# A graph network on one core: the next batch's first norm, transposes and four projection chunks moved into the second attention's tail

**Profile.** The page is one execution under the profiler, slowest core; times in us unless marked ns, Lnnn a source line. Parts: engine busy times, 40 slices in busy tenths (PEclk is TensorE's granted clock), DMA queues, the critical chain, the costliest instruction groups (busy, mean ns, idle before and its releaser), DMA issues.

```text
span 5674.8 us, 140472 instructions
## 1 busy us (share of the span) xinstructions
PE 4972.6 (88%) x58048; PEld 3872.3 (68%) x58048; DVE 4784.7 (84%) x9620; ACT 3642.3 (64%) x5809; POOL 486.6 (9%) x538
## 2 busy tenths in 40 slices
PE   7979799797997979979799797988979889798897
PEld 5767677676776767767677676776767767677676
DVE  7788887888978889788898888988889887887878
ACT  5657666576665766656666566765667656676665
POOL 0010100101001010010100101001010010100100
PEclk9989899898998989989899898998989989899998
DMA  2110121101111011120111201112011120111200
GB/s 75 39 38 17 39 53 39 38 17 45 47 39 42 13 53 39 39 46 9 53 39 39 50 5 53 39 39 53 2 54 39 39 53 2 53 39 39 53 18 23
DMA packets 124972, 213.98 MB, mean 38 GB/s; under 512 B 23088, under 2 KB 58544, under 8 KB 124336
## 3 DMA queue, kind: packets, MB, share of 16 engines
q1 hardware_dynamic: 104064, 170.47, 10.0%
q0 software_dynamic: 18432, 33.56, 3.4%
q10 hardware_dynamic: 1840, 0.96, 0.1%
HBM read 154.05 MB, written 17.30 MB: 30 GB/s over the span
## 4 chain that ended last, share of the span: by engine, by line
PE 75%; DVE 18%; issue 4%; ACT 1%; POOL 0%; DMA 0%; DVEq 0%; SPq 0%
PE pair L741 17%; PE pair L760 9%; PE pair L689 9%; PE pair L975 8%; PE pair L730 7%; PE pair L887 5%; DVE wide L1191 3%; DVE wide L1199 3%; PE pair L907 3%; PE pair L362 2%; PE pair L778 2%; PE pair L385 2%; PE pair L376 2%; DVE stats L320 2%; PE pair L829 2%
## 5 line engine op out<-in xcount | busy, mean ns | idle before, releaser
L1022 DVE CUSTOM_DVE_ANT_0 zbuf<-pair,maskN 128x1024 f32<-128x1024 f32 x1024 | 1252.3, 1223 | 88.5 <-PE pair L730 72.0
L511 ACT ACTIVATE pbuf<-zbuf,nmax 128x1024 f32<-128x1024 f32 x1024 | 1169.4, 1142 | 96.7 <-DVE nmax L1022 96.7
L741 PE MATMUL pair<-identF,pbuf 128*128 128x128 f32 x8192 | 1110.5, 279 | 20.5 <-DVE wide L1031 20.5
L741 PEld LDWEIGHTS pair<-identF,pbuf 128*128 128x128 f32 x8192 | 886.6, 141 | 212.7 <-issue 183.7
L520 ACT ACTIVATE wide<-pair 128x512 f32<-128x512 f32 x1024 | 611.0, 597 | 440.9 <-PE pair L741 414.3
L605 ACT ACTIVATE zbuf<-headpairs,theta 128x1024 bf16<-128x1024 f32 x768 | 821.2, 1151 | 13.9 <-DVE wide L1199 12.7
L1031 DVE COPY wide<-pair 128x512 f32<-128x512 f32 x1024 | 706.6, 690 | 123.2 <-PE pair L741 103.2
L907 PE MATMUL pair<-adjN,wide 128*128 128x66 f16 x8192 | 574.7, 198 | 214.6 <-DVE wide L1199 185.4
L907 PEld LDWEIGHTS pair<-adjN,wide 128*128 128x128 f16 x8192 | 540.9, 101 | 247.6 <-issue 107.3
L350 POOL TENSOR_TENSOR rstd<-vareps,nhalf 128x2 f32<-128x2 f32 x320 | 253.0, 791 | 4657.2 <-DVE vareps L326 4657.2
L760 PEld LDWEIGHTS pair<-wide,V 128*32 128x32 f32 x16384 | 390.2, 109 | 379.3 <-issue 291.1
(11 more groups left out here) (155 smaller groups left out, 7757.4 us busy)
## 6 DMA issues: line engine op xcount, KB each, us to landing
headpairs<-adjT SPq DMA_DIRECT2D x1024, 64.0 KB, 2.0
headpairs<-s_rows SPq DMA_DIRECT2D x128, 512.0 KB, 7.2
adjN<-in_adj POOLq DMA_DIRECT2D x128, 256.0 KB, 7.2
qkparts<-in_x SPq DMA_DIRECT2D x16, 1024.0 KB, 5.2
out<-x SPq DMA_DIRECT2D x64, 256.0 KB, 2.8
w<-in_L_gnn_W SPq DMA_DIRECT2D x2, 256.0 KB, 8.7
s_rows<-qkparts SPq DMA_DIRECT2D x16, 32.0 KB
wq<-in_L_gnn_Wq SPq DMA_DIRECT2D x1, 256.0 KB, 4.6
```

What stands on the lines that cost most here:

```text
L511: nc.scalar.activation(pbuf[:, u % 3, :], zbuf[:, u % 3, :], ACT.Exp, bias=nmax[:, u:u + 1], scale=-1.0, accum_out=den[:, HG * g + r:HG * ...
L741: last = nc.tensor.transpose(bank[4 + half][:, q * P:(q + 1) * P], pbuf[:, u % 3, j * P:(j + 1) * P], identF[:, :])
L1022: nc.vector.tensor_tensor_reduce(out=zbuf[:, u % 3, :], in0=pair[u % 2][:, :], in1=maskN[:, it, :], scale=-1.0, scalar=3e38, op0=ALU.add, ...
```

**Old kernel.**

| what | us |
|---|---|
| median of three runs (lowest to highest) | 5674.85 (5673.59 to 5675.18) |
| time of the profiled execution | 5676.57 |
| its span | 5674.8 |
| TensorE busy (matmul) | 4972.6 (88%) |
| VectorE busy | 4784.7 (84%) |
| ScalarE busy | 3642.3 (64%) |
| GpSimd busy | 486.6 (9%) |

**Computes.**

```python
h = jnp.maximum(_layernorm(x, axis=-1), 0.0)         # layer 0: masked attention, 8 heads
q, k, v = heads(h @ Wq + bq), heads(h @ Wk + bk), heads(h @ Wv + bv)
scores = jnp.where(mask, -jnp.inf, q @ k.T / sqrt(HD))
x = x + (softmax(scores) @ v) @ Wo + bo
h = jnp.maximum(_layernorm(x, axis=-1), 0.0)         # layer 1: messages over the graph, mean by degree
x = x + relu(h @ W_upd + mean_messages(adj, h @ W_msg) + bias)
h = jnp.maximum(_layernorm(x, axis=-1), 0.0)         # layer 2: attention of 8 heads, weights from s1 + s2
x = x + elu(layernorm_affine(softmax(leaky(s1 + s2 + emb)) @ Wh))
h = jnp.maximum(_layernorm(x, axis=-1), 0.0)         # layer 3: attention of one head
x = x + elu(softmax(leaky(f1 + f2), axis=1) @ (h @ W))
```

**Change tried.**

- The next batch's input is loaded a first time in the message layer (layer 1). VectorE takes its statistics there, GpSimd the roots; they have tiles of their own (`meanvar0`, `rstd0`, ...). The later load for the residual stays.
- ScalarE normalises the next input behind its last step of the second attention; TensorE transposes it before the picks of head 7, and runs the four chunks after them, into banks 0 to 3.
- The low part of these four chunks is made by TensorE and ScalarE: a matmul with minus the identity adds the negative of the high part in PSUM, and ScalarE rounds what is left, in place of VectorE's subtraction.
- ScalarE's share of this is put between the standardising and the exponentials of the tail.
- Gathers of heads 0 to 5 are done two heads at a time; shares of tiles 4 to 7 come after head 0's picks.
- Transposes, chunks, high and low parts, and statistics leave layer 3. Tiles that are shared move (`front_parts`, `xn0`, `hT0` in `headpairs`).

```diff
+        def less_high(pe, b, p):
+            isk, nh = (p // 2) % 2, p % 2
+            pe.wait_ge(S["qk_high"], at("qk_high", b, p + 1))
+            nc.tensor.matmul(chunk_bank(p), minusH[:, :], (KH if isk else QH)[0][:, nh * 512:(nh + 1) * 512],
+                             start=False, stop=True, skip_group_check=True).then_inc(S["qk_rest"], 1)
+        def rest_part(act, b, p):
+            isk, nh = (p // 2) % 2, p % 2
+            act.wait_ge(S["qk_rest"], at("qk_rest", b, p + 1))
+            nc.scalar.activation((KL if isk else QL)[0][:, nh * 512:(nh + 1) * 512], chunk_bank(p), ACT.Identity,
+                                 bias=(bk_c if isk else bq_c)[:, 0:1]).then_inc(S["k_parts" if isk else "q_parts"], 1)
...
@@ ScalarE, the second attention's tail
+                    if b + 1 < B:
+                        act.wait_ge(S["x_in"], at("x_in", b + 1, 16))
+                        for k in range(NT // 2):
+                            normalise(act, b + 1, 0, k, x_next)
+                        act.wait_ge(S["m_ready"], at("m_ready", b, H * OPS))
+                        for k in range(NT // 2):
+                            hT_pair(act, b + 1, 0, k, k)
                     standardise(0)
+                    if b + 1 < B:
+                        high_part(act, b + 1, 0)
                     standardise(1)
+                    if b + 1 < B:
+                        high_part(act, b + 1, 1)
                     for k in range(NT // 2):
                         if k + 2 < NT // 2:
                             standardise(k + 2)
+                        if b + 1 < B and k < 2:
+                            high_part(act, b + 1, 2 + k)
+                        elif b + 1 < B:
+                            rest_part(act, b + 1, 2 * k - 4)
+                            rest_part(act, b + 1, 2 * k - 3)
...
@@ TensorE, the second attention
+                        if h == 0:
+                            for t in range(NT // 2, NT):
+                                shares(t)
+                    if b + 1 < B:
+                        pe.wait_ge(S["head_read"], at("head_read", b, H // 2 - 1))
+                        for k in range(NT // 2):
+                            ln_pair(pe, b + 1, 0, k, k)
...
+                    if b + 1 < B:
+                        pe.wait_ge(S["hT_ready0"], at("hT_ready0", b + 1, NT // 2))
+                        for p in range(EARLY):
+                            early_chunk(pe, b + 1, p)
+                        for p in range(EARLY):
+                            less_high(pe, b + 1, p)
...
@@ TensorE, layer 3
-                        if b + 1 < B and j < 2:
-                            for k in (2 * j, 2 * j + 1):
-                                pe.wait_ge(S["wh3_copied"], at("wh3_copied", b, k + 1))
-                                ln_pair(pe, b + 1, 0, k, 4 + k)
-                        elif b + 1 < B and j < 2 + EARLY:
-                            early_chunk(pe, b + 1, j - 2)
...
@@ VectorE, message layer
+                        if b + 1 < B and j % 2 == 0:
+                            if j == 0:
+                                dve.wait_ge(S["x_seen"], at("x_seen", b, 16))
+                            norm_stats(dve, b + 1, steps, 0, j // 2, x_next)
+                        elif b + 1 < B:
+                            shift(dve, b + 1, 0, j // 2)
...
@@ VectorE, second attention and layer 3
-                            if q == 0 and h >= 2:
-                                gather(h - 2, 0, slice(0, NT))
+                            if q == 1 and h >= 2 and h % 2 == 1:
+                                gather_two(h // 2 - 1)
...
-                        for k in range(NT // 2):
-                            norm_stats(dve, b + 1, steps, 0, k, x_next)
-                        for k in range(NT // 2):
-                            shift(dve, b + 1, 0, k)
...
-                        for p in range(EARLY):
-                            low_part(dve, b + 1, p)
```

More of the change, by code:

```diff
@@ L97, in build_program @@
         s1_all = headpairs[:, :].rearrange("p (h n) -> p h n", h=H)
-        QH, QL, KH, KL = (adjT[:, k * DT:(k + 1) * DT, :] for k in range(4))
+        front_parts = pairs16[:, HG * N:H * N].rearrange("p (k n) -> p k n", k=4)
+        QH, QL, KH, KL = ((front_parts[:, k, :], adjT[:, k, :]) for k in range(4))
+        xn0 = headpairs[:, 0:NT * D].rearrange("p (t d) -> p t d", t=NT)
+        hT0 = headpairs[:, 3 * NT * D:4 * NT * D].rearrange("p (c n) -> p c n", c=DT)
         xn = qkparts[:, 0:NT * D].rearrange("p (t d) -> p t d", t=NT)
@@ L113, in build_program @@
             .rearrange("p (t h k) -> p t h k", t=NT, h=H)
-        risen = pbuf[:, :, :].rearrange("p a n -> p (a n)")[:, NT * H * HW:NT * (H + 1) * HW]\
-            .rearrange("p (t k) -> p t k", t=NT)
+        risen = pbuf[:, :, :].rearrange("p a n -> p (a n)")[:, NT * H * HW:NT * (H + 2) * HW]\
+            .rearrange("p (t h k) -> p t h k", t=NT, h=2)
         PU = wide[:, :].rearrange("p (t n) -> p t n", t=NT)
@@ L130, in build_program @@
         identH = sb("identH", [P, P], f16)
+        minusH = sb("minusH", [P, P], f16)
         nhalf = sb("nhalf", [P, NT], f32)
@@ L137, in build_program @@
         shifts = sb("shifts", [P, NT], f32)
+        meanvar0 = sb("meanvar0", [P, NT, 2], f32)
+        vareps0, rstd0, shifts0 = (sb(n, [P, NT], f32) for n in ("vareps0", "rstd0", "shifts0"))
         nmax = sb("nmax", [P, UNITS], f32)
@@ L154, in build_program @@
         f3 = sb("f3", [P, 3 + NH], f32)
-        pair = [ctx.enter_context(nc.psum_tensor(f"pair{i}", [P, 1024], f32)) for i in range(4)]
+        quad = [ctx.enter_context(nc.psum_tensor(f"quad{i}", [P, 2048], f32)) for i in range(2)]
+        pair = [quad[i // 2][:, (i % 2) * 1024:(i % 2 + 1) * 1024] for i in range(4)]
         bank = [pair[i // 2][:, (i % 2) * 512:(i % 2) * 512 + 512] for i in range(8)]
@@ L217, in _ @@
                 nc.vector.tensor_tensor(both[:, :], identF[:, 0:H], identF[:, H:2 * H], ALU.add)
+                nc.vector.tensor_scalar(minusH[:, :], identH[:, :], -1.0, None, ALU.mult)
                 for c in range(DT):
@@ L259, in build_program @@
         PER_BATCH = {
[L260 removed]
+            "x_in": 16, "x_seen": 16, "qk_rest": EARLY, "s1_out": 16, "out_written": NT // 2 * 16,
             "q_parts": DT * NH, "k_parts": DT * NH, "qk_high": 2 * DT * NH, "qk_psum": 2 * DT * NH,
@@ L296, in units_until, with load_nodes @@
             return 2 * HG - 1 if g == 0 else HG * (g + 1)
-        def load_nodes(sp, index):
-            sp.dma_start(x_next[:, :, :], x_dram[index].rearrange("(t p) d -> p t d", p=P)).then_inc(S["x_in"], 16)
+        def load_nodes(sp, index, done):
+            sp.dma_start(x_next[:, :, :], x_dram[index].rearrange("(t p) d -> p t d", p=P)).then_inc(done, 16)
         def load_adjacency(pool, index):
@@ L309, in stack @@
             for k, part in enumerate(quarters):
-                engine.dma_start(to[k * HD:(k + 1) * HD, h, :], part[rows, h // HG, :]).then_inc(done, 16)
+                engine.dma_start(to[k * HD:(k + 1) * HD, h, :], part[h // HG][rows, :]).then_inc(done, 16)
         def make_mask(dve, b, t):
@@ L315, in make_mask, with moments @@
                 .then_inc(S["masked"], 1)
+        def moments(L):
+            return (meanvar, vareps, rstd, shifts) if L else (meanvar0, vareps0, rstd0, shifts0)
         def norm_stats(dve, b, steps, L, k, nodes):
+            meanvar, vareps, _, _ = moments(L)
             for t in (2 * k, 2 * k + 1):
@@ L335, in shift @@
         def shift(dve, b, L, k):
+            meanvar, _, rstd, shifts = moments(L)
             two = slice(2 * k, 2 * k + 2)
@@ L342, in normalise @@
         def normalise(act, b, L, k, nodes):
+            _, _, rstd, shifts = moments(L)
             act.wait_ge(S[f"shift{L}_ready"], at(f"shift{L}_ready", b, k + 1))
             for t in (2 * k, 2 * k + 1):
-                nc.scalar.activation(xn[:, t, :], nodes[:, t, :], ACT.Identity, bias=shifts[:, t:t + 1],
+                nc.scalar.activation((xn if L else xn0)[:, t, :], nodes[:, t, :], ACT.Identity, bias=shifts[:, t:t + 1],
                                      scale=rstd[:, t:t + 1]).then_inc(S[f"ln_x{L}"], 1)
         def norm_root(pool, b, L, k):
+            _, vareps, rstd, _ = moments(L)
             pool.wait_ge(S[f"ln_var{L}"], at(f"ln_var{L}", b, k + 1))
@@ L367, in hT_pair @@
             act.wait_ge(S[f"ln_psum{L}"], at(f"ln_psum{L}", b, k + 1))
-            nc.scalar.activation(hT[:, :, 2 * k * P:(2 * k + 2) * P], bank[of].rearrange("p (c n) -> p c n", c=DT),
+            nc.scalar.activation((hT if L else hT0)[:, :, 2 * k * P:(2 * k + 2) * P],
+                                 bank[of].rearrange("p (c n) -> p c n", c=DT),
                                  ACT.Relu).then_inc(S[f"hT_ready{L}"], 1)
@@ L376, in query_key_half @@
                 last = nc.tensor.matmul(chunk_bank(p)[:, columns], (wk if isk else wq)[:, k, c * P:(c + 1) * P],
```

(111 more changed lines are left out.)

11 lines of the change are left out of this document (3 added, 8 removed).

**After the run.** The kernel now needs 0.92% less time.

The changed kernel takes 5623.32 us (median of four runs, 5619.24 to 5627.22) against 5675.01 us before (median of four): a ratio of 0.9908 with a 95% interval of 0.9895 to 0.9922, or 51.7 us less.

A forecast was written before the change was run, and what follows sets the result against it. TensorE was taken to set the pace in the last layer's attention; 5.9 us a batch, 88 in all, plus 7 for paired gathers gave 95 off 5674.85, so 5580 us, between 5530 and 5630.

The forecast's parts named there:

- 7 were to be gained: Paired gathers of the second attention: perhaps 0.5 us saved a batch, entered as 7 us over the run.
- The chunks and transposes are 8.6 us a batch on TensorE's chain.: Last layer's attention: 2 x 0.87 + 4 x 1.72 = 8.6 us leaves TensorE's chain in each of 15 batches.
- Of the 8.6 us only 5.9 come back: End of last layer: eighth pass's input comes at 746.0, not 743.3; passes end 5.9 us earlier a batch, 88 in all.
- The eighth pass then takes 3.45 us.: End of last layer: from its input at 746.0 the eighth pass takes 3.45 us, so passes end near 749.5.
- The tail has room: Second attention's tail: ScalarE idle 12.81 us before its first standardising; transposes, chunks and splits fit there and in gaps behind.
- the one that set a wait of TensorE against the clock: Before head 7: TensorE's wait for ScalarE's normalising costs about as much as an earlier rise of the clock returns.
- The statistics hide in the message layer.: Message layer: the statistics moved there hide behind TensorE.
- The way to the other side: Tail: half-clock chunks make high parts hold exponentials back, some 7 us a batch; about 5695 us, chance of slower 0.06.

**Why the prediction was right in direction and too high in size.**

The forecast was 5580 us, 95 us less than before, between 5530 and 5630 us; the kernel gained 51.7 us. The main cause is the one that was forecast: the next batch's transposes and chunks left TensorE's chain in layer 3. With only that TensorE work put back as unread ballast, and all else as changed, the kernel took 5678.07 us, against 5623.32 changed and 5675.01 before. The profiled executions differ by 54.6 us; of the 40 us that they fall short of the forecast, 16 lie at the end of layer 3, 14 between the second attention's first choice and layer 3's maximum (7 lost where 7 were to be gained), 7 in the first attention and 3 in the first batch's start.

- *The chunks and transposes are 8.6 us a batch on TensorE's chain.* Right; the stretch from the eighth V scaling to the last residual fell in every batch with a successor.
- *Of the 8.6 us only 5.9 come back, because GpSimd's bias add makes VectorE's eighth scaling 4.57 us long and the eighth pass must wait for it.* The mechanism is right. With the add moved into a gap of the second attention's tail the scaling took 0.35 us, the eight passes ran without a wait, and the time fell to 5556.81 us; without the add the kernel before stayed at 5673.90 us, so there it had been hidden. The Trainium skill, in "SBUF — State Buffer", section "Who interferes with whom", says that a `tensor_scalar` such as this scaling can enter a mode in which VectorE needs the port pair that it shares with GpSimd, and that whichever comes first then holds the pair for its whole instruction while the other is blocked; the trace agrees, with a scaling of 4.57 us that began 0.08 us after an add of 4.49 us, and 0.35 us without the add.
- *The eighth pass then takes 3.45 us.* Here a term was mis-sized. Where the clock held, the pass took 3.72 us and 5.6 us a batch came back instead of 5.9. In nine of the fifteen batches the granted clock fell to 0.50 before TensorE's wait of 2.8 us was over, the pass took 5.12 to 6.75 us, and 4.6 or 3.9 us came back. Over the run that is 72 us instead of 88, and 11 of the missing 16 are the clock's. "TensorE: Matmul & The Clock Gate" of the Trainium skill says, in Part 1, "What's actually happening", that the clock is throttled by default and that activity releases it; the stretches of such a batch agree, 1.00 before the wait, 0.50 at its end and behind it, 1.00 again later, and in the other six batches a wait of 2.8 to 3.0 us left it at 1.00. The slow pass also let TensorE begin the next first attention late: that took 1.4 us more behind the slowest passes, 0.5 us in the mean and 7 us over the run, a cost that the forecast did not have. None of that attention's own work ran at the low clock: in the third batch the pass took 6.74 us, and the clock was back at 1.00 6.2 us after its start. The forecast had counted the wait and not its effect on the work behind it.
- *The tail has room; what TensorE waits for before head 7's picks is given back by an earlier rise of the clock, and the paired gathers save 0.5 us a batch.* One term of this failed, the one that set a wait of TensorE against the clock and so put it at nothing. ScalarE had the room: it still waited 7.63 us there. The choices, with the paired gathers between them, took 0.9 us a batch less (54.37 us instead of 55.27 from the first to the end of the last), as a gather of two heads held VectorE for 1.97 us and two single ones for 2 x 1.15 us. TensorE's order was what cost: the sixteen transposes stood in front of head 7's picks (its sums over that head's choices). They did not wait for ScalarE's normalising, as was assumed, but for VectorE's gather of heads 4 and 5, which ended at 666.56 us in the second batch; then they took 3.68 us at a granted clock of 0.50, against 2 x 0.87 us in layer 3 before, and held the picks 2.6 us past the last choice. The earlier rise of the clock gave back only 0.6 us in the first half of the picks (3.07 instead of 3.69 us). So from the end of the last choice to the first reciprocal the changed kernel took 6.05 us instead of 4.72, and from the first choice to layer 3's maximum it lost 0.6 us a batch instead of gaining 0.5. With the transposes between the two halves of the picks the 4.72 us were back and the kernel took 5576.93 us.
- *The statistics hide in the message layer.* Right: that stretch took 54.60 us before and after.
- *The way to the other side: chunks at the half clock hold the exponentials back.* It did not come about. The chunks ran at a granted clock of 1.00, two of them in 3.68 us, near twice the 1.72 us of one chunk in layer 3 before, and VectorE never stood idle for an exponential in the tail (0.0 us before the 64 steps that read them).

The 3.3 us by which the first attention of the first batch starts later had not been counted.

**What to carry to other kernels.**

When work leaves the engine that sets the pace, ask what its slack had hidden: here a 4.5 us operation of a fourth engine, free for as long as TensorE came ten microseconds later, took back more of the gain than any cost of the moved work (66.5 us came with moving it). Cost the wait together with the clock behind it. And work that is put into a gap belongs behind what the waiting engine wants next, not in front of it: moving sixteen transposes past half a head's picks was worth 46 us, some 19 of them by the clock (next section).

**What the runs showed of the hardware.**

The same wait of TensorE, 2.8 us long, for the eighth V scaling cost a different sum from batch to batch. In the changed kernel the stretch from that scaling to the last residual took 11.19, 12.14 and 12.82 us in turn (only the 13th and 14th batch both took 11.19). With the transposes between the halves of head 7's picks it took 11.19 us in every batch and the granted clock there stayed at 1.00, though TensorE waited 2.79 us there too and the work around it was the same. A batch then lasted 344.8 us, against 347.1, 348.3 and 349.0 us in turn. In the seventh batch of either kernel the wait was longer, 3.02 us, and the clock stayed at 1.00. So whether the clock falls in such a wait depends on more than its length; no run shows what sets it. Of the 46.4 us that moving the transposes brought, some 19 us are this: summed over the run, 11.2 us in that stretch and 7.5 us in the first attention.
